# Attention: rows of maxima placed by three transfers from SBUF, without the scratch in memory

## The edit

The scratch `max_scr` is gone. Each placement was one store of 12 rows of 1 KB to memory, a wait for it, and one transfer from there to three partitions of `qa`. Now it is three transfers, each from four partitions of `max_rows` to one partition of `qa`. One semaphore for each of the two halves of `max_rows` counts them, 16 for each transfer; TensorE waits for 48 for each placement, and ScalarE waits for the placement of two chunks earlier, where it waited for the store, before it writes a half again.

```diff
-        max_stored, max_placed = m.sem("max_stored"), m.sem("max_placed")
+        max_placed = [m.sem(f"max_placed{n}") for n in range(2)]
...
+        PLACED = 16 * SPLIT
...
                     sp.wait_ge(max_rows_ready, n + 1)
-                    sp.dma_start(k.max_scr[c % 2], max_rows[:, c % 2, :]).then_inc(max_stored, 16)
-                    sp.wait_ge(max_stored, 16 * n + 16)
-                    if not first(n):
-                        sp.wait_ge(max_placed, 16 * n)
-                    sp.dma_start(qa[buf][QROWS:QROWS + SPLIT, :, c * CH:(c + 1) * CH],
-                                 k.max_scr[c % 2].rearrange("(o h) t -> o h t", o=SPLIT)).then_inc(max_placed, 16)
+                    for o in range(SPLIT):
+                        sp.dma_start(qa[buf][QROWS + o:QROWS + o + 1, :, c * CH:(c + 1) * CH],
+                                     max_rows[o * HG:(o + 1) * HG, c % 2, :]).then_inc(max_placed[c % 2], 16)
...
-                            pe.wait_ge(max_placed, 16 * (CPS * s + c + 1))
+                            pe.wait_ge(max_placed[c % 2], PLACED * (CPS // 2 * s + c // 2 + 1))
...
-                def take_rows(n, c, at_bank):
-                    act.wait_ge(max_turned, n + 1)
-                    if not (isinstance(n, int) and n < 2):
-                        act.wait_ge(max_stored, 16 * (n - 1))
+                def take_rows(s, c, at_bank):
+                    act.wait_ge(max_turned, CPS * s + c + 1)
+                    if not first(s) or c >= 2:
+                        act.wait_ge(max_placed[c % 2], PLACED * (CPS // 2 * s + c // 2))
...
-        self.max_scr = dram("max_scr", [2, SPLIT * HG, CH], BF16)
```

More of the change, by code:

```diff
@@ L893, in stage @@
                             at_bank = s_bank(("rows", CPS * TURN_MAXIMA[n][1] + TURN_MAXIMA[n][0]), buf)
-                            take_rows(CPS * turned[0] + turned[1], turned[1], at_bank)
+                            take_rows(*turned, at_bank)
                 for c in range(2):
-                    take_rows(c, c, c)
+                    take_rows(0, c, c)
                 all_stages(act, stage)
```

## The program it belongs to

```python
...
        scores = jnp.einsum('bhqd,bhkd->bhqk', Qr, Kr) * DH ** (-0.5)
        causal = jnp.triu(jnp.ones((t, t), dtype=bool), 1)
        neg = jnp.finfo(scores.dtype).min
        scores = jnp.where(causal[None, None], neg, scores)
        pattern = jax.nn.softmax(scores, axis=-1)
        heads = jnp.einsum('bhqk,bhkd->bhqd', pattern, Vh)
...
```

## The kernel as it stood

| | |
|---|---|
| median of 3 runs | 2526.34 us |
| profiled execution: time, span | 2524.06 us, 2522.3 us |
| attention | from about 232 to 1160 us of the span |
| TensorE, VectorE, ScalarE busy in 460 to 570 us | 108.89, 87.46, 77.41 of 110 us |
| the same in 790 to 900 us | 107.36, 88.18, 78.38 of 110 us |
| granted clock of TensorE in these two | 0.98, 1.00 |
| DMA share in these two | 0.27, 0.29 |
| DMA share, 225 to 275 us, in tenths | 9 in most of 40 slices |

### One profiled run, no edit

How to read it: one execution, slowest core, us unless ns; L and a number is a source line. 1 busy time by engine, 2 the same in 40 slices (tenths; PEclk the granted TensorE clock), 3 DMA queues, 4 the chain that set the end, 5 groups by cost and what they waited for, 6 DMA issues and landing times. The chain is left out here.

```text
span 2522.3 us, 39140 instructions
## 1 busy us (share of the span) xinstructions
PE 2205.9 (87%) x12968; PEld 1402.0 (56%) x12968; DVE 1698.6 (67%) x2697; ACT 1274.8 (51%) x2451; POOL 870.0 (34%) x1055
## 2 busy tenths in 40 slices
PE   3786899999999999998799789963999999999991
PEld 1674233333333333325677556642888888888881
DVE  4784878788777878855688768864455555555456
ACT  1232377677767777775233244421455555555453
POOL 2355123131212312112455422445344434444341
PEclk8897799999999999999899889985999999999996
DMA  4259702240404220003000100014443433453326
GB/s 173 95 160 181 101 2 33 38 68 3 69 3 69 26 45 2 2 1 105 1 0 0 33 0 1 34 38 166 156 158 135 137 130 130 153 174 136 133 72 212
DMA packets 126576, 200.18 MB, mean 79 GB/s; under 512 B 13696, under 2 KB 98688, under 8 KB 124992
## 3 DMA queue, kind: packets, MB, share of 16 engines
q1 hardware_dynamic: 108976, 140.13, 16.6%
q0 software_dynamic: 15600, 52.25, 11.0%
q10 hardware_dynamic: 1824, 5.52, 1.3%
HBM read 150.97 MB, written 46.88 MB: 78 GB/s over the span
## 5 line engine op out<-in xcount | busy, mean ns | idle before, releaser
L907 DVE TENSOR_REDUCE tile_max<-p_m 128x2 f32<-128x1024 f32 (+3 forms) x640 | 651.1, 1060 | 143.7 <-PE p_m L769 75.2
L869 ACT ACTIVATE probs<-p_s 128x512 f32<-128x512 f32 (+3 forms) x1280 | 597.0, 535 | 241.7 <-PE p_s L778 236.7
L2093 PE MATMUL p_up<-f_xT,f_w 128*128 128x512 f32 (+1 forms) x2304 | 463.4, 351 | 8.8 <-POOL f_w L2256 8.8
L2093 PEld LDWEIGHTS p_up<-f_xT,f_w 128*128 128x128 f32 x2304 | 368.7, 189 | 59.1 <-issue 9.2
L715 POOL TENSOR_SCALAR_AFFINE_SELECT probs<-probs 128x128 f32<-128x128 f32 x512 | 145.0, 292 | 718.5 <-ACT probs L869 709.7
L765 PE MATMUL p_m<-ka,qa 96*128 96x512 bf16 (+3 forms) x1280 | 362.2, 366 | 30.9 <-PEq L330 18.8
L2256 POOL TENSOR_TENSOR f_w<-f_raw,f_w 128x1024 fp32r<-128x1024 f32 x96 | 231.5, 2415 | 399.0 <-ACT f_w L2145 399.0
L778 PE MATMUL p_s<-qa,ka 99*128 99x512 bf16 (+3 forms) x1280 | 352.6, 352 | 18.2 <-ACT probs L869 6.9
L792 PE MATMUL p_o<-probs,va 128*32 128x512 f32 (+3 forms) x2560 | 300.6, 541 | 0.3 <-POOL probs L715 0.3
L2108 PE MATMUL p_y<-f_w,f_hidden 128*128 128x256 f32 x1872 | 255.8, 283 | 28.8 <-DVE f_hidden L2210 14.9
L2108 PEld LDWEIGHTS p_y<-f_w,f_hidden 128*128 128x128 f32 x1872 | 237.3, 188 | 50.6 <-issue 31.5
(11 more groups left out here) (251 smaller groups left out, 2579.7 us busy)
## 6 DMA issues: line engine op xcount, KB each, us to landing
f_raw<-in_W1a SPq DMA_DIRECT2D x24, 1024.0 KB, 6.7
f_raw<-in_W1b SPq DMA_DIRECT2D x24, 1024.0 KB, 9.0
f_raw<-in_W SPq DMA_DIRECT2D x24, 1024.0 KB, 11.3
qk_scr<-parts SPq DMA_DIRECT2D x48, 256.0 KB, 2.5
qa<-qk_scr POOLq DMA_DIRECT2D x42, 256.0 KB, 15.4
ka<-qk_scr POOLq DMA_DIRECT2D x42, 256.0 KB, 17.1
v_scr<-wqkv_raw SPq DMA_DIRECT2D x32, 256.0 KB, 3.3
g_ys<-y_rows SPq DMA_DIRECT2D x16, 512.0 KB, 8.7
```

The source lines that it names most:

```text
L869: nc.scalar.activation(probs[:, (buf * UNITS + n) % NPROBS, h, lo:CH], p_s[:, s_bank(("exp", HG * n + h), buf), lo:CH], ACT.Exp, scale=DH ...
L907: nc.vector.tensor_reduce(out=tile_max[:, 2 * hp:2 * hp + 2, i, bank], in_=p_m[:, at_bank, :, 0:width], op=ALU.max, axis=AX.X).then_inc(ma ...
L2093: last = nc.tensor.matmul(p_up[:, f % 2, ab, 0:size], w1[:, wh, ab * KT + kt, f * P:(f + 1) * P], xT[:, t % 2, xh, kt, 0:size], start=(kt, ...
```

## Measured

Run time stayed within half a per cent, down by 0.41%.

| | before | after |
|---|---|---|
| median | 2526.34 us (7 runs, 2524.86 to 2531.87) | 2517.28 us (7 runs, 2514.50 to 2519.69) |
| ratio, 95% interval | | 0.9959 [0.9947, 0.9970] |
| profiled execution: time, span | 2524.06, 2522.3 us | 2514.50, 2512.8 us |

What follows compares the result with a forecast made beforehand. The prediction took TensorE to bound the kernel in attention, busy 107 to 109 of every 110 us. From 2526.3 it took 6.5 us, for 5 to 6.6 of waits and 1 to 2 of clock: about 2520 us, range 2513 to 2531.

Steps and rivals of the forecast that it cites:

- the wait lies where the loads fill the DMA engines, in five placements of chunk 3: First scores of chunk 3 in attention: TensorE waits five times for rows placed during loads, 6.6 us in all, 1.9 at most.
- the direct transfers meet the load too, and land about when the store did, so 5 to 6.6 us of the wait go: Chunk 3's placement: three direct transfers land about 456.4 us plus some tenths, near TensorE's readiness at 456.94; 5 to 6.6 us gained.
- a dip of the clock goes with the longest wait, 1 to 2 us: Matmul after the longest wait: 1.03 us for two against 0.60 undisturbed; without the wait, 1 to 2 us may be spared.
- the likeliest outcome that it named, within 0.3%: Whole kernel: time within 0.3% of before, chance 0.58; faster by over 0.3% had 0.30.
- The feared way to the other side: Placements under load: three transfers in series, 8.19 us each, 79 us lost, 2605 us; full form unlikely, slower by over 0.3% 0.12.

## Afterwards

### Why the prediction was right in its mechanism and short in its size

The main cause of the measured outcome: the rows of maxima of chunk 3 were placed while GpSimd's queue was loading a later stage, and their second hop could be issued only after the first had come through the busy DMA engines. TensorE, which bounds attention, waited 6.6 us for them in five stages, and lost more at half clock after such a wait. One hop fewer leaves 0.9 us of the waits and none of the half clock behind them. With only these rows placed directly the kernel took 2517.22 us, and with all rows but these placed directly 2529.3 us, against 2528.13 before on the same chip; the change itself took 2517.28 us against 2526.34.

The step "the wait lies where the loads fill the DMA engines, in five placements of chunk 3" was right. With both hops kept and the loads issued later, the kernel took 2514.71 us, ratio 0.9948 [0.9934, 0.9963], and no wait was left. The change and the later loads together brought 0.9952 [0.9938, 0.9965], no more.

The step "the direct transfers meet the load too, and land about when the store did, so 5 to 6.6 us of the wait go" came out in its sum, 5.7 us (6.6 to 0.9), but not in its landing. Where a wait of 0.46 us dates it, the three transfers had landed 9.40 us after the first issue. At the same placement before the change the store alone took 7.91 us and both hops 10.35, so the way became 0.95 us shorter, and the direct transfers landed 1.5 us behind the store's time where some tenths were forecast. That most of the wait went all the same was in part luck: TensorE also came later to the scores. In the second stage it was ready 8.73 us after the store's issue before the change, and reached them 9.28 us after the first issue with the change. So some of the wait may have gone over into the work before it: what is left of attention without waits and clock is 1.0 us longer in the profiled execution with the change, though between all seven kernels it differs by 2.6. Why TensorE came later is not shown.

The step "a dip of the clock goes with the longest wait, 1 to 2 us" had the dip right and its size too small. In the profiled execution of the kernel before, that dip cost 2.9 us: 27.85 us between two marks that stood 23.01 us apart after the change, less the wait of 1.93 (3.4 us by the granted clock, as 10 us times one minus the clock in each stretch of 10 us). Dips can also follow more than one wait. With all rows but chunk 3's placed directly, three of five waits of 1.8 to 2.1 us had one behind them, 5.1 us in all by the same sum; with a hop that does no work put ahead, two of five had, 6.8 us in all. In the four kernels whose waits for the placement were about 0.5 us or less, or gone, none followed such a wait. The prediction counted one small dip where it should have priced them beside the waits.

Its sum was 6.5 us where the medians fell by 9.1: 2520 us against 2517.28. In the pair of profiled executions attention itself fell by 6.4 us, close to that sum: 5.7 of waits and 1.7 of clock, less the 1.0 above. That agreement is luck in part, as the dip behind an unrelated stall happened to cost 1.7 us more after the change and so hid half of the 3.4 us saved behind the wait. The range held the time, but the likeliest outcome that it named, within 0.3%, did not come: the ratio of 0.9959 is 0.41% below one.

Before the change 461 to 465 us was granted a clock of 0.50, that is 1.2 GHz, behind the wait of 1.93 us; the same stretch after the change had 1.00. The Trainium skill, in "TensorE: Matmul & The Clock Gate", section "What's actually happening", says that a gate sets the array's clock by how busy TensorE has lately been, with 1.2 and 2.4 GHz as its levels. The trace agrees with this. Why only some waits were followed by a dip is not settled by these runs: over the three kernels with long waits, six waits of 1.82 to 3.23 us were, and nine of 0.43 to 2.33 us were not.

The feared way to the other side, three transfers one behind another, each with the delay of a hop, did not come: three of them landed in 9.40 us under load, where one store took 7.91 us at the same placement and one hop within SBUF 8.95 in the second stage. The delay was paid once, not three times. Three transfers from SBUF do cost something when the loads have drained, 3.10 us against 2.47 for one from memory, which counts only where they come last.

The profiled spans differ by 9.5 us, attention from its first rows to its last output by 6.4 of them. The other 3.1 us lie before and behind attention, in stretches that the change does not touch. There single executions differ: from the last copy of attention to the end the profiled ones took 1363.6 to 1365.8 us in seven kernels. From the start of the span to the first rows of chunk 1 they took 261.5 to 263.5 us. The 9.1 us of the medians are the safer number, and the profiled execution before, at 2524.06 us, was one of the faster ones. The clock's part in them can be estimated from the span and mean granted clock of every execution, as span times one minus clock, over the whole program: 166.4 us on average in 23 executions of the kernel before, 161.5 in five with only chunk 3 placed directly and 162.4 in five with the later loads, so 4 to 5 us of means that fell by 11.5 and 13.0 us; it was 161.7 us in seven of the change. That again is more than the 1 to 2 us of the prediction, though this estimate does not say where in the program the clock was lost.

### What to carry to other kernels

A chain of small transfers pays the load on the DMA engines once for each link that waits for the one before it; its bytes hardly count. Before rebuilding the chain, see what fills the engines at the time: issuing the loads 12 units later in a stage of 40, here an edit of a few lines, gave 0.9948 where the rebuilt chain gave 0.9959, with intervals that overlap. When a wait of the bounding TensorE is priced, look also at the granted clock of the 10 us behind it, for the clock can cost more than the wait: 2.9 us beside 1.93 at the longest one here.

### What the runs showed of the hardware

A transfer of 12 KB took 1.35 us from issue to the release of the next on free DMA engines. Under the loads of GpSimd's queue it took 8.19 us to memory and 8.95 us within SBUF, both in the second stage; in the third and fifth the store took 6.55 and 7.91 us. The Trainium skill, in "DMA: Bandwidth & Descriptors", section "Issuing engines are not separate DMA queues", says that transfers of the scalar, sync and gpsimd engines end on the same 16 DMA engines and interleave there. The runs agree: when the loads were issued later, the store of SyncE's queue fell from 8.19 to 1.35 us. That they interleave does not make the delay small: at the start of attention before the change the store, issued at 242.89 us, took 13.64 us, with the DMA engines full (share 1.04 in 243 to 256 us).

A dip of the clock seen in all kernels had another source than the placements. TensorE stood 3.44 us before and 3.13 us after the change on what the trace calls issue:

```profile
727.23 0.60 PE L778 MATMUL p_s<-qa,ka 99*128 99x512 bf16 x2 [3.44 <-issue]
```

```profile
720.78 1.03 PE L776 MATMUL p_s<-qa,ka 99*128 99x512 bf16 x2 [3.13 <-issue]
```

The granted clock was 0.91 and 0.92 in the two stretches of 10 us from 720 us on before, and 0.66 and 1.00 after. With the change this is all that the clock cost in attention, 3.4 us. Over the seven kernels the stall was 3.1 to 3.6 us and the dip behind it cost 1.7 to 5.1 us; none of them was without it, and what causes the stall is open.
